# One 128 by 128 product in place of two of 64 by 64 in a tally of edges

### What does this kernel compute?

```python
e = jax.nn.leaky_relu(a_src[src] + a_dst[dst], negative_slope=0.2)
e_max = jax.ops.segment_max(e, dst, num_segments=M)
ee = jnp.exp(e - e_max[dst])
denom = jax.ops.segment_sum(ee, dst, num_segments=M)
alpha = ee / (denom[dst] + 1e-16)
msg = h[src] * alpha[:, :, None]
agg = jax.ops.segment_sum(msg, dst, num_segments=M)...
```

### What does the change do?

A product takes both halves of the entries at once: 128 loaded columns (a, value of the low digit) by 128 streamed columns (a, value of the high digit), into a 128 by 128 block of the bank. Of that block only the two 64 by 64 blocks on the diagonal are read; the other two are sums that nothing uses. The copy out reads the two diagonal blocks one by one, four copies in place of two.

```diff
         def multiply(bank, hot, ms, start, stop):
             for m in ms:
-                for a in range(2):
-                    low, high = (hot[:, d, a, :, m] for d in range(2))
-                    last = nc.tensor.matmul(bank[64 * a:64 * a + 64, 0:64], low, high, start=(start and m == ms[0]),
-                                            stop=(stop and m == ms[-1]), tile_position=(0, 64 * a))
+                low, high = (hot[:, d, :, :, m].rearrange("p a v -> p (a v)") for d in range(2))
+                last = nc.tensor.matmul(bank[:, 0:P], low, high, start=(start and m == ms[0]),
+                                        stop=(stop and m == ms[-1]))
             return last
...
-            pe.wait_ge(counted, 2)
+            pe.wait_ge(counted, 4)
...
             for odd in range(2):
-                nc.vector.tensor_copy(f.total[:, odd, :, odd], ring[:, 0, 0:64]).then_inc(counted, 1)
+                for half in range(2):
+                    r = slice(64 * half, 64 * half + 64)
+                    nc.vector.tensor_copy(f.total[r, odd, :, odd], ring[r, 0, r]).then_inc(counted, 1)
```

### What did one profiled run look like?

One profiled execution on the slowest core, in us unless ns is written; L12 is line 12 of the kernel. 1 busy time (PEld: TensorE's weight loads), 2 busy tenths in 40 slices (PEclk: granted clock), 3 DMA queues, 4 the chain that ended last, 5 costly groups with the idle time before them and its releaser, 6 DMA issues. The chain is left out here.

```text
span 2431.6 us, 27104 instructions
## 1 busy us (share of the span) xinstructions
PE 1910.8 (79%) x9142; PEld 903.0 (37%) x9142; DVE 1573.1 (65%) x3641; ACT 1039.2 (43%) x1727; POOL 722.2 (30%) x703
## 2 busy tenths in 40 slices
PE   2976986788599756779976888878878877988953
PEld 1323422332243233546643222322322324774533
DVE  4787777868686875555736575565566554545657
ACT  1433141233304215535542667656656563114534
POOL 3302600630170031024442312323313222116770
PEclk8988898889789878879997999999999986668986
DMA  6002100300120000021002111011101000005110
GB/s 197 1 21 62 40 2 25 78 18 20 30 72 1 21 8 1 1 92 31 1 30 65 42 32 39 31 29 27 42 17 51 3 5 15 1 1 113 10 9 35
DMA packets 55445, 80.18 MB, mean 33 GB/s; under 512 B 17249, under 2 KB 28503, under 8 KB 55072
## 3 DMA queue, kind: packets, MB, share of 16 engines
q1 hardware_dynamic: 44806, 69.14, 9.6%
q10 hardware_dynamic: 6426, 7.99, 1.5%
q0 software_dynamic: 4096, 1.58, 1.3%
HBM read 50.13 MB, written 24.68 MB: 31 GB/s over the span
## 5 line engine op out<-in xcount | busy, mean ns | idle before, releaser
L2475 DVE TENSOR_REDUCE f_half_max<-f_ring 128x1 f32<-128x512 f32 x512 | 334.0, 684 | 271.8 <-PE f_ring L2138 271.0
L2358 ACT ACTIVATE f_probs<-f_ST 128x512 f32<-128x512 f32 x512 | 292.8, 597 | 209.1 <-PE f_ST L2165 205.0
L2138 PE MATMUL f_ring<-f_stacks 96*128 96x512 bf16 x512 | 205.6, 402 | 53.1 <-DVE f_half_max L2475 26.1
L809 DVE TENSOR_REDUCE att_half_max<-att_ring 128x1 f32<-128x512 f32 x256 | 163.5, 685 | 88.7 <-PE att_ring L691 87.3
L2165 PE MATMUL f_ST<-f_stacks 99*128 99x512 bf16 x512 | 202.0, 400 | 11.8 <-ACT f_probs L2358 11.8
L792 ACT ACTIVATE att_probs<-att_ST 128x1024 f32<-128x1024 f32 x128 | 129.4, 1024 | 154.1 <-PE att_ST L716 153.9
L2182 PE MATMUL f_O<-f_probs,f_v_ext 128*32 128x512 f32 x1024 | 152.1, 669 | 0.1
L3198 POOL DMA_INDIRECT ti_row<-features,slot_from x128 | 130.6, 1020 | 56.8 <-issue 56.8
L2138 PEld LDWEIGHTS f_ring<-f_stacks 96*128 96x128 bf16 x512 | 50.5, 99 | 244.6 <-DVE f_half_max L2475 151.7
L734 PE MATMUL att_O<-att_probs,v_ext 128*64 128x512 f32 x512 | 134.5, 652 | 6.6 <-DVE att_den L828 6.6
L716 PE MATMUL att_ST<-stacks 96*128 96x512 bf16 (+1 forms) x512 | 136.4, 395 | 0.0
(11 more groups left out here) (594 smaller groups left out, 3688.5 us busy)
## 6 DMA issues: line engine op xcount, KB each, us to landing
f_stacks<-f_parts SPq DMA_DIRECT2D x192, 64.0 KB, 2.2
parts_dram<-l_parts SPq DMA_DIRECT2D x8, 768.0 KB, 3.6
stacks<-parts_dram SPq DMA_DIRECT2D x24, 256.0 KB, 9.7
stacks<-parts_dram ACTq DMA_DIRECT2D x24, 256.0 KB, 10.7
f_parts<-f_parts SPq DMA_DIRECT2D x8, 768.0 KB, 3.5
es_raw<-L_ffn_edge_index SPq DMA_DIRECT2D x8, 512.0 KB, 4.6
bm_mix<-mix SPq DMA_DIRECT2D x8, 512.0 KB, 9.7
xn_cm<-x SPq DMA_DIRECT2D x4, 512.0 KB, 3.5
```

Source lines behind the costliest of these rows:

```text
L809: nc.vector.tensor_reduce(half_max[:, h % 2, t, n:n + 1], ring[:, i % RING], AX.X, ALU.max, negate=True).then_inc(reduced, 1)
L2138: nc.tensor.matmul(ring[:, i % RING], f.stacks[0:STACK, 0, at, t * P:(t + 1) * P], f.stacks[0:STACK, 1, at, n * BANK:(n + 1) * BANK], star ...
L2358: nc.scalar.activation(f.probs[:, s % PROBS, n * BANK:(n + 1) * BANK], ST[:, i % HALVES], ACT.Exp).then_inc(probs_ready, 1)
L2475: nc.vector.tensor_reduce(f.half_max[:, h % 2, t, n:n + 1], ring[:, i % RING], AX.X, ALU.max, negate=True).then_inc(reduced, 1)
```

### How long did it take before?

| | before |
|---|---|
| time, median of 3 | 2422.49 us (2422.45 to 2431.73) |
| span of the profiled execution | 2431.6 us |
| TensorE matmul busy | 1910.8 us (79%) |
| VectorE busy | 1573.1 us (65%) |
| tally products (line 2046) | 1024, 90.6 us busy, from 2043.4 to 2174.8 us |
| one-hots (line 2493) | 512, 72.5 us busy, from 2034.5 to 2163.8 us |

### What did the forecast say?

TensorE was taken to bound the last tail of the fourth layer. Tally products went from 87 to 86 us, with a few us counted for what is fixed per instruction: 2418 us predicted, range 2392 to 2434.

### Did it help?

The edit cost 1.1% of the run time.

The kernel with the change takes 2454.84 us (median of 4 runs, 2448.64 to 2458.78), the kernel before beside it 2423.48 us (2422.45 to 2431.73): a ratio of 1.0113, 95% interval 1.0088 to 1.0138. It is slower by 31 us.

What follows compares the result with a forecast made beforehand.

Steps and rivals of the forecast that it cites:

- TensorE bounds the stretch: Last tail of the fourth layer, 2060 to 2175 us: TensorE busy 58.98 of 60 and 53.92 of 55 us.
- The pace of a small product, 85 ns: Tally products back to back: 128 take 10.84 us; reading f_hot's columns 64 elements apart was claimed to set the pace.
- Per column that is 1.3 ns: Tally products: one of 128 takes about 168 ns, so 512 x 168 is 86 us against 1024 x 85, 87 us.
- The eight products of three loaded columns: Profile before the change: their loads start within 0.21 us, under 30 ns each, so an instruction pair doesn't set the pace.
- The strongest way to slower: Tally: unhidden 128-column load, about 80 ns more per product, 41 us, 2455 us; chance of slower by over 0.5% 0.17.
- The opposite, faster: Tally: wide product 107 ns or less, 31 us less, about 2399 us; chance of faster by over 0.5% 0.41.

### Why was the prediction wrong?

**The main cause.** A wide product has to stream 128 columns of the one-hot tile that lie 64 elements apart, and takes 250 ns. The two small ones that it replaces streamed 64 each at the same time, into the two halves of the array's columns, and the pair took 168 ns. The times follow the streamed columns, and far less the loaded ones; products that share the array take somewhat longer than one by itself:

| loaded by streamed, both with a step of 64 | products that start together | ns for all of them |
|---|---|---|
| 32 by 64 | 4 | 196 |
| 64 by 64 (before) | 2 | 168 |
| 128 by 64 | 1 | 147 |
| 64 by 128 | 2 | 278 |
| 96 by 128 | 1 | 232 |
| 128 by 128 (the change) | 1 | 250 |

Half of the wide product's sums are never read, but their columns are streamed all the same. Per pair of entries that is 250 - 168 = 82 ns; 512 x 82 ns is 42 us, and the trace has the tally's busy time at 132.0 us in place of 90.6. From 2054 to 2175 us the changed kernel's TensorE is busy without a gap, so most of it reached the end: 2454.84 us against 2423.48.

- *TensorE bounds the stretch, and its in-order queue passes a change of the products on to the tail.* Right. Of 41.4 us more of products 8.7 fell into idle time of TensorE; its other work in the stretch takes 5.5 us less by busy time, and 27.2 us were left in the stretch from the first product to the layer's last matmuls.
- *The pace of a small product, 85 ns, is set by reading columns 64 elements apart, since it follows neither the clock nor the number of instructions.* Right as to the reading. With both operands' columns side by side, so that other entries are read, and nothing else changed in the changed kernel, a wide product took 57 ns in place of 250, and the whole kernel 2395.02 us, a ratio of 0.9873 to the kernel before (0.984 to 0.9906). With the streamed columns alone packed it took 91 ns, with the loaded ones alone 216. The Trainium skill's page "SBUF — State Buffer" (section "Door 1: The DMA port swizzle") says that "each access that crosses to a new line pays a penalty", with lines of 16 bytes; a step of 64 bf16 elements takes a new line for each column, and the trace agrees in direction, 216 ns against 57.
- *Per column that is 1.3 ns, so a product of 128 takes about 168 ns, as two of 64 do.* This is the step that failed. 84 ns is not the time of a product of 64 but half of the 168 ns in which two ran side by side, so dividing it by 64 gives no price of a column. With 128 columns loaded, where a product runs by itself, 64 streamed columns took 147 ns and 128 took 250, where the sum had 168: 1.61 ns a column and some 44 ns that don't grow with them. The eight products of three loaded columns, which the prediction used to show that an instruction is cheap, show the overlap: with 128 streamed columns each they start in pairs, a pair every 55 ns.
- *The strongest way to slower: the wide load no longer runs under the product of the other half, about 80 ns per product, 2455 us.* The size was met, and the reason holds in part. What was lost is the work of the two halves side by side, but the load is the smaller part of it: when the wide load was packed, only 34 of the 250 ns went, and 216 are still 48 more than the pair took. That the forecast of this way came out at 2455 us is therefore partly luck. When the small products of one half were issued four in a row, the pace stayed at 83 ns and the time at 2425.91 us (ratio 1.0009, 0.9993 to 1.0026); the first ones of each run started in pairs there too, so that order doesn't speak against the overlap.
- *The opposite, faster: a good part of the 85 ns is fixed.* Refuted. The wide product would have taken 107 ns or less, and took 250. Of the 44 ns that don't grow with the stream 34 are the strided load.

What stays open: no run made the small products of 64 by 64 run one at a time, the records don't name the half that a product goes to, and that the small products run side by side is read from their starts, from the table and from the eight products of three loaded columns. Why 96 loaded columns take 18 ns less than 128, and which part of the read path makes a streamed column cost 1.6 ns, was not measured.

### What carries over to other kernels?

Before merging small products into one wide one whose extra blocks are thrown away, look in the trace whether the small ones start two or four at a time. If they do, their pace is not the time of one product, and the wide one gives up that overlap: here 250 ns against 168 for the pair. And when a trace shows small matmuls at a pace that ignores the clock, look at the step of the streamed operand: packing that alone took the wide product from 250 to 91 ns, though a real kernel would have to pay for writing the tile in that order.

### What did the runs show of the hardware?

- Products loaded into different columns of the array ran at the same time: with 64 loaded columns they start in pairs, with 32 in fours, with 96 or 128 one by one. Pairs of 128 packed streamed columns came every 55 ns at a clock of 1.00, though four for one place were issued in a row.
- A streamed column with a step of 64 bf16 elements costs 1.61 ns with 128 loaded columns (147 to 250 ns for 64 columns more), and for a pair of products with 64 loaded columns each 1.72 ns (168 to 278). It is the same at either level of the clock: products of some 250 ns ran at a granted clock of 0.50 and of 1.00 (1.2 and 2.4 GHz).
- A strided load of 128 columns adds about 34 ns to a product, with a strided stream (216 to 250 ns) as with a packed one (57 to 91).
- Packed, 128 by 128 products of bf16 with a new load each follow one another every 57 ns at a clock of 1.00, so the load doesn't show. The Trainium skill's page "TensorE: Matmul & The Clock Gate" (section "Back-to-back issue gap") has N / 2.4 + 2.5 ns for isolated warm matmuls, 56 ns at 128 columns, and about 81 ns for a stream of pairs of load and matmul; this case is such a stream, and its 57 ns agree with the first and not with the second, and where a page and a trace differ the measurement decides.
